# Attention with a LoRA feed-forward on one core: the output products are spread over the half heads of two groups, the bias goes to GpSimd, the score rows are cut in equal halves, and the order in the halves is new

## The edit

- The 16 output products of a unit stood as fillers in four places: eight in the two halves of head 2, four in the last half head and four after it. Now each half head makes two. Those of heads 0 and 1 (`p` 0) are made in heads 2 and 3 of their unit, those of heads 2 and 3 (`p` 1) in heads 0 and 1 of the next unit. Only the last unit makes its eight `p` 1 products after its last half head.
- Five lists of letters replace three, with letters of their own for output products (O), the next unit's value projection (P) and the turning of the values (X).
- A score row from 4 on, of 640 to 1024 columns, is written across the border of two banks with the same number of columns on each side; before, 512 were on one side and the rest on the other.
- The bias was added by two matmuls with one row of weights to each of the 16 tiles of the linear layer. Now it is loaded to all partitions and GpSimd adds it to `Y` ahead of the tile's sum.
- At the start, the first load of `x` is in two halves, and the splits of the two larger weights of the linear layer come after the first two turned tiles on ScalarE and VectorE, where they came before them.
- At the end each tile is stored by itself, where four were stored together.
- Two weights change places in the order of preparation, and GpSimd waits for a slot's last reader before it splits the next weight.

```diff
--- before.py
+++ after.py
@@ -27,36 +27,39 @@
 WEIGHTS = ["k", "q0", "v", "q1", "q2", "q3", "o0", "o1", "o2", "o3"]
 INPUTS = ["k", "q0", "v", "q1", "q2", "q3"]
-PREPARED = ["o0", "o1", "q0", "k", "v", "o2", "o3", "q1", "q2", "q3"]
-EARLY = "F S T S T V S S T T V F V V F F F F F F F"
-LATE = "T T S T S V T V F V T S T V T V T S V T V F V V F F F F F F"
-LAST = "T F T T V F V T V T V S T V S T V S T V S V V V F F F F F F"
-def fillers(u, last):
+PREPARED = ["o0", "o1", "q0", "k", "v", "q1", "o2", "o3", "q2", "q3"]
+FIRST = "X F X T S T S T V S T V S V O O V"
+EARLY = "T S F T S T V S V S T O O V V"
+THIRD = "T S F T V S T S S T V V O O V"
+LATE = "T T T S S F V T V T V T O V T V T S S O V T V V V"
+LAST = "T F T T V F V T V T V S T O V S T V S T V S V O V F V P P"
+def parts(u):
     q = lambda h, c: ("project", u, f"q{h}", c)
-    out = lambda p, c: [("output", u, p, 4 * c + t) for t in range(4)]
-    parts = [[q(1, 0)], [q(1, 1)], [q(2, 0)], [q(2, 1)], [q(3, 0)] + out(0, 0), [q(3, 1)] + out(0, 1), [],
-             out(1, 0)]
-    if last:
-        return parts, out(1, 1)
-    n = u + 1
-    parts[6] = [("project", n, "q0", 0)]
-    parts[7] = [("project", n, "k", 0), ("project", n, "k", 1), ("project", n, "q0", 1)] + parts[7]
-    return parts, [("project", n, "v", 0), ("project", n, "v", 1)] + out(1, 1)
-def unit(u, last):
-    parts, tail = fillers(u, last)
-    steps = [("turn_v", u, 0), ("turn_v", u, 1)]
+    out = lambda u, p, t: [("output", u, p, t), ("output", u, p, t + 1)]
+    projected = [[q(1, 0)], [q(1, 1)], [q(2, 0)], [q(2, 1)], [q(3, 0)], [q(3, 1)], [], []]
+    outputs = [out(u - 1, 1, 2 * n) if u else [] for n in range(4)] + [out(u, 0, 2 * n) for n in range(4)]
+    if u + 1 < UNITS:
+        projected[6] = [("project", u + 1, "q0", 0)]
+        projected[7] = [("project", u + 1, "k", 0), ("project", u + 1, "k", 1), ("project", u + 1, "q0", 1)]
+    return projected, outputs
+def unit(u):
+    last = u + 1 == UNITS
+    projected, outputs = parts(u)
+    steps = []
     for h in range(REP):
-        for c, pattern in ((0, EARLY), (1, LATE if h + 1 < REP else LAST)):
+        early = FIRST if h == 0 else THIRD if h + 1 == REP else EARLY
+        for c, pattern in ((0, early), (1, LATE if h + 1 < REP else LAST)):
             n = 4 * (c + 1)
             if c == 0:
                 scores = [("scores", u, h, i) for i in range(4, 8)]
@@ -65,12 +68,15 @@
             else:
                 scores = [] if last else [("scores", u + 1, 0, i) for i in range(4)]
             of = {"T": [("turn", u, h, c, j) for j in range(n)], "V": [("values", u, h, c, j) for j in range(n)],
-                  "S": scores, "F": list(parts[2 * h + c])}
+                  "S": scores, "F": projected[2 * h + c], "O": outputs[2 * h + c],
+                  "P": [] if last else [("project", u + 1, "v", n) for n in range(2)],
+                  "X": [("turn_v", u, n) for n in range(2)]}
             for letter in pattern.split():
                 if of[letter]:
                     steps.append(of[letter].pop(0))
-            assert not any(of.values()), (h, c, of)
-    return steps + tail
+    if last:
+        steps += [("output", u, 1, t) for t in range(NT)]
+    return steps
 def tensor_order():
...
@@ -145,9 +151,9 @@
     began = [at[steps.index(("turn_v", u, 0))] for u in range(UNITS)]
     due = [[] for _ in at]
     for u, weights in weight_order().items():
-        for k, w in enumerate(weights):
-            t = (began[u] if u >= 0 else 10.0) + WEIGHT_SPAN * k / len(PREPARED) + us
-            due[sum(x < t for x in at[:-1])].append(w)
+        for k, (v, w) in enumerate(weights):
+            t = 10.0 + 12.5 * k if u < 0 else began[u] + WEIGHT_SPAN * PREPARED.index(w) / len(PREPARED)
+            due[sum(x < t + us for x in at[:-1])].append((v, w))
     return due
...
@@ -272,13 +277,17 @@
         lin_high = ctx_high[:, :, :].rearrange("p a b -> p (a b)")
         lin_low = ctx_low[:, :, :].rearrange("p a b -> p (a b)")
         LIN = {"ar": (0, KT * AR), "b": (KT * AR, HID), "base": (KT * AR + HID, KT * HID)}
-        lin_bias = KT * HID + KT * AR + HID
-        lin_raw = probs[:, 2 * HID:2 * HID + lin_bias]
-        bias_raw = R_sb[0:1, :]
+        lin_raw = probs[:, 2 * HID:2 * HID + KT * HID + KT * AR + HID]
+        bias = R_sb
         rows = (rope[:, :, :], probs[:, 2 * HID:6 * HID].rearrange("p (t h) -> p t h", t=4))
         xn = probs[:, 0:2 * HID].rearrange("p (n h) -> p n h", n=2)
         lora = probs[:, prob_at[NT] - NT * AR:].rearrange("p (t n) -> p t n", t=NT)
         hidden, router = lora[:, :, 0:ER], lora[:, :, ER:AR]
+        def lora_slot(t):
+            return NT - 1 - t
         hT_high = PT_high[:, 0:2, :].rearrange("p a b -> p (a b)").rearrange("p (t n) -> p t n", t=NT)
         hT_low = PT_low[:, 0:2, :].rearrange("p a b -> p (a b)").rearrange("p (t n) -> p t n", t=NT)
...
@@ -358,9 +368,13 @@
             at, n, _ = PLACES[step]
             return ring[:, at, :] if n == 1 else ring[:, at:at + n, :]
+        def first_part(i):
+            return (i + 1) * P // (2 if i >= 4 else 1)
         def score_place(u, h, i):
-            at = PLACES["scores", u, h, i][0]
-            return ring[:, :, :].rearrange("p a b -> p (a b)")[:, at * HALF:at * HALF + (i + 1) * P]
+            at = PLACES["scores", u, h, i][0] * HALF + (HALF - first_part(i) if i >= 4 else 0)
+            return ring[:, :, :].rearrange("p a b -> p (a b)")[:, at:at + (i + 1) * P]
         def turned_place(step):
             return turned_ps[(turn_number[step] - 1) % TURNS]
@@ -422,6 +436,10 @@
                 if n > 1:
                     if seen.new(ctx_made, n - 1):
                         sp.wait_ge(ctx_made, n - 1)
+                else:
+                    if seen.new(bias_added, BATCH * NT):
+                        sp.wait_ge(bias_added, BATCH * NT)
                 row = row_sums[n % 4].rearrange("(a n) -> a n", a=1)
                 sp.dma_start(R_sb[:, :], row.to_broadcast([P, HALF])).then_inc(r_loaded, 16)
...
-            load_x(PARKED, 0)
+                sp.dma_start(out_tiles[b][:, tiles, :], Y[:, tiles, :]).then_inc(stored[c], 16)
+            def store_tile(b, t):
+                need = read_number["output", b * NKV + NKV - 1, 1, t]
+                if seen.new(ring_read, need):
+                    sp.wait_ge(ring_read, need)
+                sp.dma_start(out_tiles[b][:, t:t + 1, :], Y[:, t:t + 1, :]).then_inc(stored[t // 4], 16)
+            for n in range(2):
+                tiles = slice(2 * n, 2 * n + 2)
+                sp.dma_start(Y[:, tiles, :], x_tiles[PARKED][:, tiles, :]).then_inc((first_loaded, y_loaded[0])[n], 16)
             sp.dma_start(ident[:, :], eye).then_inc(eye_loaded, 16)
             load_x(PARKED, 1)
             load_rows(0)
@@ -489,10 +515,11 @@
                 for u, w in weights[n]:
                     load_weight(u, w)
                 for _, u, p, t in outputs[n]:
-                    if u % NKV == NKV - 1 and p == 1 and t % 4 == 3:
+                    if u + 1 == UNITS and p == 1:
+                        store_tile(u // NKV, t)
+                    elif u % NKV == NKV - 1 and p == 1 and t % 4 == 3:
...
@@ -523,9 +551,12 @@
                 own(nc.gpsimd.tensor_tensor(out=scl[:, n % 2, :], in0=as_float, in1=scl[:, n % 2, :], op=ALU.mult))
             def split_weight(u, w):
                 n, slot = weight_number[u, w], WEIGHTS.index(w)
+                if u:
+                    before = ("output", u - 1, int(w[1]) // 2, NT - 1) if w[0] == "o" else ("project", u - 1, w, 1)
+                    if seen.new(ring_full, ring_number[before]):
+                        pool.wait_ge(ring_full, ring_number[before])
                 own(nc.gpsimd.tensor_scalar(W_high[:, slot, :], scl[:, n % 2, :], 0.0, 1.0, ALU.add, ALU.mult))
...
                     pool.wait_ge(ring_full, need)
                 for dst, src in zip((xnT_high, xnT_low), xn_parked):
                     pool.dma_start(dst[:, :, half(c)], src[:, :, half(c)]).then_inc(xn_back[c], 16)
+            def add_bias(b, t):
+                if seen.new(lin_loaded["bias"], 16):
+                    pool.wait_ge(lin_loaded["bias"], 16)
+                if b == PARKED:
+                    if seen.new(xn_ready, t + 1):
+                        pool.wait_ge(xn_ready, t + 1)
+                else:
+                    if seen.new(y_loaded[t // 4], 32):
+                        pool.wait_ge(y_loaded[t // 4], 32)
+                nc.gpsimd.tensor_tensor(out=Y[:, t, :], in0=Y[:, t, :], in1=bias[:, :],
+                                        op=ALU.add).then_inc(bias_added, 1)
             def rope_add(u, w, c):
                 n = rope_number[u, w, c]
...
@@ -594,18 +640,13 @@
                     if name != "b":
                         src, dst = src.rearrange("(k p) n -> p k n", p=P), dst.rearrange("p (k n) -> p k n", k=KT)
                     act.dma_start(dst, src).then_inc(lin_loaded[name], 16)
```

(108 more changed lines are left out.)

## The computation

```python
q = _dequant_matmul(hidden_states, qw_q, scales_q).reshape(b, s, NH, HD).transpose(0, 2, 1, 3)
k = _dequant_matmul(hidden_states, qw_k, scales_k).reshape(b, s, NKV, HD).transpose(0, 2, 1, 3)
v = _dequant_matmul(hidden_states, qw_v, scales_v).reshape(b, s, NKV, HD).transpose(0, 2, 1, 3)
q = _apply_rope(q, cos, sin)
k = _apply_rope(k, cos, sin)
...
scores = jnp.einsum('bhqd,bhkd->bhqk', q, k) / math.sqrt(HD)
scores = jnp.where(causal[None, None], scores, jnp.finfo(scores.dtype).min)
attn = jax.nn.softmax(scores.astype(jnp.float32), axis=-1).astype(q.dtype)
ctx = jnp.einsum('bhqk,bhkd->bhqd', attn, v)
ctx = ctx.transpose(0, 2, 1, 3).reshape(b, s, NH * HD)
return _dequant_matmul(ctx, qw_o, scales_o)
...
h = jnp.einsum('nd,erd->ner', xf, A_stack)
h = h * combine[..., None]
lora_out = jnp.einsum('ner,eor->no', h, B_stack) * SCALING
base_out = xf @ W_base.T + b_base
out = base_out + lora_out
...
xn = _layernorm(x, axis=-1)
x = x + _L0_attn_ref(xn, ...) + _L0_ffn_ref(xn, ...)
```

## The kernel as it stood

| | us |
|---|---|
| time, median of 3 (lowest to highest) | 2313.26 (2312.51 to 2314.02) |
| the profiled execution: its time / its span | 2313.35 / 2311.4 |
| PE busy | 2168.8 (94%) |
| PEld busy | 1812.0 (78%) |
| DVE busy | 1503.3 (65%) |
| POOL busy | 1189.0 (51%) |
| ACT busy | 991.1 (43%) |
| PE on the chain that ended last | 84% |

### Its profile

The page is one execution under the profiler, slowest core; times in us unless marked ns, Lnnn a source line. Parts: engine busy times, 40 slices in busy tenths (PEclk is TensorE's granted clock), DMA queues, the critical chain, the costliest instruction groups (busy, mean ns, idle before and its releaser), DMA issues.

```text
span 2311.4 us, 31090 instructions
## 1 busy us (share of the span) xinstructions
PE 2168.8 (94%) x11424; PEld 1812.0 (78%) x11424; DVE 1503.3 (65%) x3015; ACT 991.1 (43%) x2194; POOL 1189.0 (51%) x1096
## 2 busy tenths in 40 slices
PE   6999999999999999999999999999999999999998
PEld 5778777887877788787777877878787787878776
DVE  5547666666766666676665667666666766666675
ACT  2125354444535444453543435444443544444353
POOL 1236545554654645465464556546465654645541
PEclk9999999999999999999999999999999999999999
DMA  6302222121222213132254313222221222212111
GB/s 221 119 5 65 60 55 61 40 64 42 65 60 55 64 37 65 42 65 60 56 123 124 65 40 66 60 55 50 52 64 41 66 60 50 55 52 63 42 39 51
DMA packets 168826, 145.57 MB, mean 63 GB/s; under 512 B 26210, under 2 KB 125282, under 8 KB 168163
## 3 DMA queue, kind: packets, MB, share of 16 engines
q1 hardware_dynamic: 165360, 137.80, 25.0%
q0 software_dynamic: 2112, 4.19, 0.6%
q10 hardware_dynamic: 1202, 1.59, 0.2%
HBM read 132.80 MB, written 10.75 MB: 62 GB/s over the span
## 4 chain that ended last, share of the span: by engine, by line
PE 84%; DVE 12%; DMA 2%; issue 2%; POOL 1%; ACT 0%; SPq 0%; POOLq 0%; DVEq 0%; ACTq 0%
PE ring L945 41%; PE O_ps L945 17%; PE ring L1073 15%; PE turned L1084 8%; DVE probs L849 3%; DVE rope L840 2%; DVE rope L839 2%; DVE rope L838 2%; DVE PT_low L769 1%; DMA scl<-in_scales_q 1%; PE turned L1055 1%; PE turned L993 0%; DMA R_sb<-row_sums 0%; PE ring L1016 0%; DMA Y<-in_x 0%
## 5 line engine op out<-in xcount | busy, mean ns | idle before, releaser
L588 ACT ACTIVATE PT_high<-turned 128x512 fp32r<-128x512 f32 (+3 forms) x772 | 361.7, 485 | 603.1 <-PE turned L1084 573.0
L646 ACT ACTIVATE probs<-probs,negmax 128x128 f32<-128x128 f32 (+7 forms) x512 | 397.9, 777 | 265.0 <-DVE negmax L849 264.8
L769 DVE TENSOR_TENSOR PT_low<-turned,PT_high 128x512 fp32r<-128x512 f32 (+3 forms) x772 | 417.9, 554 | 143.2 <-ACT PT_high L588 139.4
L545 POOL TENSOR_TENSOR rope<-rope 128x512 f32<-128x512 f32 x160 | 206.4, 1290 | 513.8 <-DVE rope L840 513.8
L849 DVE CUSTOM_DVE_ANT_0 probs<-ring,mask_row 128x128 f32<-128x128 f32 (+7 forms) x512 | 386.2, 754 | 98.1 <-PE ring L1073 95.8
L1084 PE MATMUL turned<-ident,probs 128*128 128x128 f32 x2304 | 361.1, 275 | 0.0
L945 PE MATMUL O_ps<-PT_high,V_high 128*128 128x512 f32 (+3 forms) x768 | 306.1, 399 | 55.3 <-DVE PT_low L769 53.9
L884 DVE TENSOR_TENSOR Y<-ring,Y 128x512 f32<-128x512 f32 x256 | 175.5, 691 | 222.1 <-PE ring L945 220.8
L1084 PEld LDWEIGHTS turned<-ident,probs 128*128 128x128 f32 x2304 | 274.3, 141 | 52.6 <-issue 0.4
L945 PE MATMUL ring<-xnT_high,W_high 128*128 128x512 f32 x768 | 305.4, 398 | 0.0
L945 PE MATMUL ring<-xnT_high,W_low 128*128 128x512 f32 x768 | 300.0, 391 | 0.0
(11 more groups left out here) (102 smaller groups left out, 3665.8 us busy)
## 6 DMA issues: line engine op xcount, KB each, us to landing
R_sb<-row_sums SPq DMA_DIRECT2D x128, 256.0 KB, 4.0
raw<-in_qw_q SPq DMA_DIRECT2D x64, 256.0 KB, 4.2
scl<-in_scales_q SPq DMA_DIRECT2D x64, 256.0 KB, 8.6
raw<-in_qw_o SPq DMA_DIRECT2D x64, 256.0 KB, 4.6
scl<-in_scales_o SPq DMA_DIRECT2D x64, 256.0 KB, 5.0
Y<-in_x SPq DMA_DIRECT2D x4, 1024.0 KB, 5.9
raw<-in_qw_k SPq DMA_DIRECT2D x16, 256.0 KB, 8.7
scl<-in_scales_k SPq DMA_DIRECT2D x16, 256.0 KB, 9.5
```

Of the source, the lines that this page charges most:

```text
L545: nc.gpsimd.tensor_tensor(out=rope_a[:, n % 2, :], in0=rope_a[:, n % 2, :], in1=rope_b[:, n % 2, :], op=ALU.add).then_inc(rope_sum, 1)
L588: return nc.scalar.activation(dst, src, ACT.Copy)
L646: nc.scalar.activation(probs[:, at], probs[:, at], ACT.Exp, bias=negmax[:, i:i + 1], scale=-1.0, accum_out=sums[:, i:i + 1]).then_inc(exp_ ...
L769: nc.vector.tensor_tensor(out=dst, in0=src, in1=high.bitcast(f32), op=ALU.subtract).then_inc(pt_low, 1)
```

## On the chip

Run time went down by 6.8%.

| | before | after |
|---|---|---|
| time, median, us | 2312.89 | 2157.12 |
| lowest to highest, us | 2312.42 to 2314.02 | 2154.86 to 2157.95 |
| ratio of the times | | 0.932, 95% interval 0.931 to 0.933 |
| span of the profiled execution, us | 2311.4 | 2153.0 |
| PE busy, us | 2168.8 | 2108.5 |

A forecast was written before the change was run, and what follows sets the result against it. TensorE, busy for 94% of the span, was taken to bound the units. Savings of 82 (order), 7.7 (bias), 12 (equal halves), 6 (start) and 2 (end), about 110 us, gave 2204 us, between 2175 and 2243.

The forecast's parts named there:

- The order: In the units: the new order of TensorE's work takes about three quarters of 108.4 us of idle time, some 82 us.
- the two big waits: TensorE's idle time in the units: 54.5 us before score rows and 53.9 us before products with the values, 108.4 us together.
- The reason given for the rotation's wait: Before row 5: it needs the bank of the projection just ahead, and VectorE has not made the rotation's terms; 54.5 us.
- The bias: In the linear layer: taking the bias off TensorE frees 32 matmuls of 512 columns, 7.7 us.
- The equal halves: In score rows 4 and 5: equal column halves run at the long rows' pace, 6 us for row 4, 12 us in all.
- Row 5: In the score rows: equal halves save about as much here as the 6 us of row 4.
- The start and the end: Start: the 8.7 us wait for the first turned tile loses some 6 us; end: smaller stores give back 2 of 4.6 us.
- The way to the other side: In 128 half heads: VectorE's two sums delay maxima and low parts, 1 us more wait each, 2332 us; chance of slower 0.02.

## Afterwards

### Why the prediction was too small

The direction was right and the size was wrong: 110 us were forecast and 155.8 us measured, 2204 us (2175 to 2243) against 2157.1 us. The main cause of the gain is the new order of TensorE's work, lists and spread together. With the old order put back into the new kernel the time was 2305.4 us, so the order is worth 148.3 us; everything else is worth under 9 us with the old order.

**The order, forecast at 82 us, measured at 148.** This is the step that failed, and it failed twice: more of the idle time went, and the busy time fell with it.

The price of a wait was read as its idle time, since TensorE's idle time was held to be the only part that the order can take. The prediction took the 108.4 us of TensorE's idle time in the two big waits and expected three quarters, 82 us, to go. More went: the waits inside the units were 121.7 us with the old order in the new kernel and 15.7 us after, 106.0 us less. And idle time is not the whole price: TensorE's busy time fell too, by 43.4 us, which the prediction put at nothing. The two make 149.4 of the 150.1 us by which the spans of the two profiled executions differ. These kernels have the same 11392 matmuls:

| kernel | waits in the units | their idle time, us | PE busy, us |
|---|---|---|---|
| after | 24 | 15.7 | 2108.5 |
| spread under the old lists | 103 | 85.0 | 2139.0 |
| old order in the new kernel | 136 | 121.7 | 2151.9 |

From the first to the third row the busy time grows by 43.4 us for 112 waits, from the first to the second by 30.5 us for 79 waits, 0.39 us each. A part of that is the clock: TensorE was busy at 1.2 GHz for 9.1 us in the kernel after, for 18.5 us with the spread alone and for 15.2 us with the old order. Half of the difference taken off, 40.4 and 25.8 us are left, an estimate of 0.36 and 0.33 us each.

The starts of matmuls show where most of it sits. A turned tile of four transposes takes 0.356 us up to the start of the step behind it, and 0.604 us where a score row behind it waits; that score row then takes 1.123 us, and 1.140 us where it did not wait. Behind a turned tile, a values product of 384 columns takes 0.608 us where the next product need not wait (in the kernel after) and 0.769 us where it waits; the next product, of 256 columns, then takes 0.458 us instead of 0.352. So a wait hides about 0.25 us beside its idle time. The larger part is the run-out of the matmul in front of it, by which its busy time exceeds the pace of a stream: in a stream the next matmul starts 0.227 us after a 512-column one, but with nothing behind it that matmul counts as busy for its full 0.389 us.

Other waits show as next to no idle time, since they are hardly longer than the run-out. They are seen at the weight loads (waits of TensorE's weight loads for low parts, before and after):

```profile
PEld O_ps L945 <- DVE PT_low L769: 87.1, 119, 2.5
```

```profile
PEld O_ps L985 <- DVE PT_low L813: 17.1, 20, 1.3
```

The weight loads waited 119 times for a low part where the matmuls show 67 waits before; after, both show 20. With the old order in the new kernel it is 120 against 70. The short ones stand behind a turned tile of two transposes, of which each second half has one: up to the values product behind it 0.36 us of TensorE's busy time pass with the old order and 0.14 us in the kernel after (means), and the idle time there is 0.02 us. That is 0.22 us for each of 64, 14 us. An estimate from these steps for the 43.4 us is 112 waits of 0.25 us, 14 us for the short ones and 3 us for the clock, 45 us. It leaves out that a step also runs differently beside other neighbours: row 6 takes 1.22 us in the old order and 1.35 us in the new one.

Where only a 128-column matmul stands in front of the wait, as in the kernel with the new lists alone, less is hidden: its busy time is 52.2 us above that of the kernel after, about 32 us of which are the clock's, which leaves 20 us for 122 waits more. The Trainium skill, in "TensorE: Matmul & The Clock Gate", section Single matmul latency, gives (398 + N) / 2.4 ns for a single bf16 matmul, an estimate of 379 ns for 512 columns; the trace's 389 ns, for this kernel's own operands, lies close to it. The second half of head 1 had 12.73 us busy of 12.76, and still gave back 0.58 us; one of the short waits lies in it.

Both parts of the order are needed, and their gains do not add up. From 2305.4 us, spreading the output products under the old lists gave 51 us, the new lists with bunched output products gave 8 us, and both gave 148. With the spread alone the 63 waits for the rotation's terms stay (59.4 us). About 15 of its 2254.1 us lie in two units at the change of sequence, where slow transfers of row sums hold it up and 1.2 GHz is granted for 13.7 us in all. With the lists alone the rotation's waits go, but TensorE waits 58.6 us for the exponentials and 42.9 us for low parts, and 19 stretches of 3.4 us at 1.2 GHz, most of them behind gaps of 2 us, cost 32 us more. The pair of output products at the end of a first half covers two delays at once: the last low part, and the maximum and exponential of row 7.

**The reason given for the rotation's wait was incomplete.** The prediction named two things that make the projection's bank free in time: row 4 ahead of the projection, and a score row, two turned tiles and a values product between it and the bank's next user. Row 4 ahead of the projection alone, in the kernel before, removed the 54.5 us wait and made the kernel 59 us slower: 2372.6 us. The first values product then waited for a low part that VectorE makes behind the rotation's three operations, 145.3 us in 130 waits. The new lists put a second score row ahead of that values product. And in head 0 of each unit the new list (`X F X T S`) still has the projection ahead of row 4, and row 5 still takes the projection's bank, yet no wait for the rotation is left there: one half of the values' turning and one turned tile more now stand between the two. The statement that the new order puts row 4 ahead of the projection is wrong for these 16 heads.

**The bias, forecast at 7.7 us, measured at about 5.** With it back on TensorE the kernel took 2162.5 us. Two errors partly cancel. The 32 matmuls were not worth 0.24 us each: a tile of the linear layer in the later part takes 4.345 us with them and 3.485 without, 0.43 us for each, 14 us in all. But without them TensorE runs into the routing, waits 6.1 us for it, and works at 1.2 GHz for the 6.2 us behind that wait, which costs some 3 us: 14 - 6.1 - 3 is about 5.

**The equal halves, forecast at 12 us, measured at 8.** With the rows cut at 512 columns the new kernel took 2165.5 us. Row 4 gives what was forecast, 0.098 us for each of 64 (6.3 us; 6 were forecast), behind turned tiles as it now stands. Row 5, expected to give as much, gives nothing: 1.123 and 1.127 us. Its short piece of 256 columns was as good as two of 384. The other 2 us of the measured 8.3 are not traced to a row. Under the old order the gain of row 4 went into longer waits: the wait for the rotation behind it grew by 6.3 us.

**The start and the end.** The 8.7 us wait for the first turned tiles became waits of 4.6 us in three pieces. The first projection begins 11.1 us sooner, of which the bias is 6.3 us (128.2 against 134.5 us with it on TensorE); the rest, about 5 us, was forecast at 6. The end was forecast at 2 us and gave 2.1.

**The way to the other side**, that VectorE would delay both maxima and low parts by 1 us in each half head, did not come. VectorE is busy for 9.69 of 13.20 us in a first half and 11.40 of 14.93 us in a second one.

**What stays open:** the share of the start that each of the two edits there brings (the load in two halves, the later splits) was not tried apart. Nor was the new order of the weights: the kernel with the old order in it takes that back too, so the 148 us are those of lists, spread and weight order together. That the stretches at 1.2 GHz come from the gaps in front of them is argued from their order in time; 13 of the 17 gaps of 2 us in the kernel with the new lists alone were followed by one.

### What to carry to other kernels

When a wait of TensorE is to be removed, price it at its idle time and what it hides in "busy", here about 0.25 us on top of an idle time of 0.9 us, and count the waits at the weight loads too, where the short ones are seen: idle time and "busy" then both fall, with no work taken away. Independent work such as output products is worth most where the engines beside TensorE have their longest chain, so spread it to every period by that, and look at the period's length, not only at the waits: one letter exchanged moved a wait of 54.5 us to another place and made it larger. Try the parts of a new order together, since one alone may show next to nothing (8 us here) of what both bring (148 us).

### What the runs showed of the hardware that was not expected

- Two matmuls with one row of weights and 512 columns lengthened a tile by 0.86 us, 0.43 us each, where 512-column matmuls with 128 rows of weights follow each other in 0.227 us.
- Short waits for a low part showed at the weight loads and hardly at the matmuls: two transposes counted as busy for 0.36 instead of 0.14 us, with 0.02 us of idle time behind them.
- A score row of 768 columns costs the same as 512 and 256 or as 384 twice (1.127 and 1.123 us); a row of 640 costs 0.098 us more as 512 and 128 than as 320 twice.
- Idle gaps of 2 us in TensorE, and pairs of 1.1 and 0.5 us, were followed by stretches of 3.4 us at 1.2 GHz, 19 times in 15 units with the new lists alone, and a gap of 6.1 us contains the beginning of one of 10.2 us. Not each gap of 2 us was followed by such a stretch. In the kernel after, the units have one such stretch of 3.4 us, in the first unit.
